# Token-major layernorms and products with transposing transfers, in a whole attention and feed-forward layer

## The chip, the cores and the metric

One Trainium2 chip, all 8 of its cores, with no exchange between them: each core takes one of the 8 sequences of the batch. The metric is the device time in microseconds (us) of the slowest core. On each core TensorE multiplies, VectorE (DVE in the profile) and ScalarE (ACT) work on the results, SyncE (SP) issues most DMAs and GpSimd (POOL) issues the loads that turn float32 weights into bf16.

## The reference, cut to what matters

The input is 8 x 4096 tokens of 1024 float32 values. Per sequence:

```
a   = layernorm(x)                        # first layernorm, no weight or bias
q   = relu(a @ Wq + bq); k = relu(a @ Wk + bk)      # 16 heads of 64
v   = a @ Wv + bv;       u = a @ Wu + bu
kv  = clamp(k^T @ v per head)             # needs every token of the sequence
o   = q @ kv per head
o   = layernorm(o) * ln_w + ln_b          # second layernorm
x1  = x + (u * o) @ Wo + bo
b   = layernorm(x1)                       # third layernorm
h   = gelu(b @ W1'^T + b1); out = x1 + h @ W2'^T + b2
```

W1' and W2' are W1 and W2 plus `scale` times products of rows of b: tokens 1 to 16 of the sequence give one factor for each row and one for each column. These are folded into the weights before the two feed-forward products.

## The kernel before, in words

A core's 4096 tokens are 8 tiles (t) of 512. All matrices are held feature-major: 128 partitions are 128 of the 1024 features, and the 8 groups of features (chunks) of 512 tokens lie side by side. A matmul is 128x128 by 128x512 unless said otherwise; one product of 1024 x 1024 on a tile is 64 of them. The host hands x in and takes the output in that form, transposed.

**Stage 1** runs over the tiles and makes k, v and kv. The order on TensorE is written out in `pe` (L275 to L299): for each of the 4 groups of 128 tokens (u) four products of 8 matmuls (L290), two for k and two for v, and for the group before it `kk` (L220), 8 small matmuls. A sum over features is a sum over partitions here, so the first layernorm of the next tile costs TensorE `stats1` (L209, L212): 8 matmuls for the mean and 8 for the mean of squares against a matrix of 1/1024. ScalarE makes the bf16 copy and its squares (L412, L414) and the reciprocal deviation (L418, L422, L424), VectorE subtracts and multiplies (L591, L602). The result goes to DRAM (L807) for stage 2. The weights of k and v come through GpSimd's DMAs (L853 to L858), the first tile of x, the constants, the biases and the second tile through SyncE's (L796 to L802), in that order.

**Stage 2** runs over the tiles again. `group_order` (L20) lists the groups of TensorE, which take four PSUM banks in turn, so that each group waits for the eviction of the group four before it. In tile t: q of tile t+1 (L326), u of tile t (L335), the mean for the second layernorm (L241), and then a loop of 8 in which an attention group of tile t+1 (L355, its matmul L230), a group of the output projection (L360, "o" below) and the statistics `stats2` (L249) and `stats3` (L257, L259) alternate. `stats3` is the third layernorm's pair of matmuls per chunk. In tiles 2 to 5 there are 64 small matmuls in all (L349), which spread the tokens for the fold over the partitions. In place of q for tile 8 there are the first 8 groups of the feed-forward of tile 0. SyncE loads the stored first layernorm of tile t+2 when u of tile t is done (L817, L818), the x of the next tile (L827), and stores x1 (L828) and the third layernorm (L821).

**Stage 3** is the feed-forward. Of tile 0 the first product (L270) is 256 matmuls, and the second (L383) waits for each weight block's load (L884) and fold on VectorE (L777); for tiles 1 to 7 each tile is 256 matmuls of L270 and 256 of L397 with all weights in place. GpSimd loads the 8 blocks of W1 and the 8 of W2 one after the other (L866 to L884), each behind the wait that frees its memory.

## Time and profile before

| what | value |
|---|---|
| time, median of 3 runs | 1635.82 us (1635.81 to 1636.26) |
| the profiled execution's own time | 1637.14 us |
| its span, slowest core (core 5) | 1635.5 us |
| spans of the 8 cores | 1628.9 to 1635.5 us |
| mean granted TensorE clock per core | 0.997 to 0.999 |
| TensorE busy | 1569.4 us, 96% |
| VectorE busy | 581.8 us, 36% |
| ScalarE busy | 546.1 us, 33% |
| DMA | 147.14 MB, mean 90 GB/s |

The span is the time from the first to the last instruction of the slowest core, and the execution's own time is 1.6 us longer. Matmul durations in the profile overlap, since matmuls are pipelined: the distance from one to the next is what a matmul costs, not its mean duration.

### The profile page before, as it was taken

What the parts mean: (1) busy time and instruction counts of PE and PEld (TensorE: products, weight loads), DVE (VectorE), ACT (ScalarE), POOL (GpSimd) and SP (SyncE); (2) the same over time, 40 slices, a digit from 0 to 9 for tenths busy, and PEclk for the clock granted to TensorE, in tenths of its full rate; (3) what the DMA queues carried; (4) which work ended last, traced back from release to release, by engine and by line L of the source; (5) the groups of instructions that cost most, each with busy time, mean ns of one, the idle gap of its engine ahead of it and who ended that gap; (6) DMA issues with size and microseconds to landing.
All of it is one profiled execution on the core that took longest, in us unless ns stands there. A gap on an engine that the chain in (4) does not pass through costs nothing.

```text
span 1635.5 us, 20564 instructions; the slowest of 8 cores (1628.9 to 1635.5 us)
## 1 busy us (share of the span) xinstructions
PE 1569.4 (96%) x7424; PEld 713.8 (44%) x7424; DVE 581.8 (36%) x921; ACT 546.1 (33%) x834; POOL 12.5 (1%) x27
## 2 busy tenths in 40 slices
PE   2799999999999999998989999999999999999999
PEld 0344444444444444443434444444444444444444
DVE  0665666346666877768660000000100000001001
ACT  2543452246655566554103113023031030130320
POOL 0000000000000000000000000000000000000000
PEclk9999999999999999999999999999999999999999
DMA  9964221523424343658743120110111201201101
GB/s 195 199 155 134 93 78 39 143 54 127 130 77 154 104 155 89 170 150 173 181 89 103 45 84 1 59 71 33 39 58 39 85 5 52 78 0 39 65 14 39
DMA packets 22704, 147.14 MB, mean 90 GB/s; under 512 B 2768, under 2 KB 2768, under 8 KB 11472
## 3 DMA queue, kind: packets, MB, share of 16 engines
q1 hardware_dynamic: 19296, 118.57, 21.7%
q0 software_dynamic: 3312, 27.26, 9.8%
q8 instruction: 63, 1.03, 0.3%
q14 instruction: 33, 0.27, 0.1%
HBM read 122.76 MB, written 50.33 MB: 106 GB/s over the span
## 4 chain that ended last, share of the span: by engine, by line
PE 88%; DMA 9%; issue 1%; DVE 1%; ACT 0%; SPq 0%; DVEq 0%; POOLq 0%; ACTq 0%
PE psum L270 25%; PE psum L397 24%; PE psum L290 14%; PE psum L199 13%; PE psum L360 6%; DMA w<-w2t 5%; DMA ident<-cst_b 2%; DMA w<-w1t 2%; PE psum L249 1%; PE psum L230 1%; PE psum L220 1%; PE psum L241 1%; PE psum L259 1%; PE psum L257 1%; PE psum L212 1%
## 5 line engine op out<-in xcount | busy, mean ns | idle before, releaser
L270 PE MATMUL psum<-l3c,w 128*128 128x512 bf16 x2048 | 447.0, 380 | 6.4 <-ACT h_sb L516 6.4
L516 ACT ACTIVATE h_sb<-psum,cf 128x512 bf16<-128x512 f32 x256 | 175.2, 687 | 654.5 <-PE psum L270 654.4
L397 PE MATMUL psum<-h_sb,w 128*128 128x512 bf16 x1792 | 387.9, 379 | 0.0
L270 PEld LDWEIGHTS psum<-l3c,w 128*128 128x128 bf16 x2048 | 200.8, 98 | 250.4 <-issue 10.9
L791 DVE SCALAR_TENSOR_TENSOR outc<-psum,cf,x_sb 128x512 f32<-128x512 f32 x64 | 47.8, 750 | 731.0 <-PE psum L397 725.4
L397 PEld LDWEIGHTS psum<-h_sb,w 128*128 128x128 bf16 x1792 | 175.3, 98 | 211.4
L290 PE MATMUL psum<-wk_sb,ln 128*128 128x512 bf16 x512 | 119.5, 385 | 20.2 <-DVE ln L602 20.1
L360 PE MATMUL psum<-prod,wo_sb 128*128 128x512 bf16 x512 | 120.8, 379 | 1.2 <-ACT e_sb L555 0.4
L290 PE MATMUL psum<-wv_sb,ln 128*128 128x512 bf16 x512 | 115.7, 379 | 0.0
L199 PE MATMUL psum<-ln,wq_sb 128*128 128x512 bf16 x512 | 114.9, 379 | 0.0
L199 PE MATMUL psum<-ln,wu_sb 128*128 128x512 bf16 x512 | 111.8, 379 | 0.0
L290 PEld LDWEIGHTS psum<-wk_sb,ln 128*128 128x128 bf16 x512 | 50.4, 98 | 84.2 <-issue 25.6
L360 PEld LDWEIGHTS psum<-prod,wo_sb 128*128 128x128 bf16 x512 | 50.0, 98 | 61.7 <-issue 2.8
L199 PEld LDWEIGHTS psum<-ln,wu_sb 128*128 128x128 bf16 x512 | 50.0, 98 | 60.3
L199 PEld LDWEIGHTS psum<-ln,wq_sb 128*128 128x128 bf16 x512 | 50.0, 98 | 57.9
L290 PEld LDWEIGHTS psum<-wv_sb,ln 128*128 128x128 bf16 x512 | 48.8, 98 | 53.1
L714 DVE SCALAR_TENSOR_TENSOR x_sb<-psum,cf,x_sb 128x512 f32<-128x512 f32 x64 | 48.1, 751 | 57.2 <-PE psum L360 57.1
L428 ACT ACTIVATE k_tm<-k_tm 128x1024 bf16<-128x1024 bf16 x32 | 33.8, 1056 | 98.7 <-DVE k_tm L608 98.7
L500 ACT ACTIVATE ub<-psum,cf 128x512 f32<-128x512 f32 x64 | 44.0, 687 | 65.9 <-DVE prod L704 33.5
L383 PE MATMUL psum<-h_sb,w 128*128 128x512 bf16 x256 | 57.7, 387 | 7.1 <-DVE w L777 7.1
L608 DVE TENSOR_TENSOR k_tm<-psum,bc_sb 128x512 bf16<-128x512 f32 x64 | 44.1, 689 | 45.3 <-PE psum L290 45.3
L777 DVE SCALAR_TENSOR_TENSOR w<-e_sb,oddf,w 128x256 bf16<-128x256 bf16 x128 | 51.4, 478 | 22.1 <-DMA w<-w2t 22.1
(75 smaller groups left out, 1011.7 us busy)
## 6 DMA issues: line engine op xcount, KB each, us to landing
x_sb<-xt SPq DMA_DIRECT2D x11, 2048.0 KB, 11.0
x_d<-x_sb SPq DMA_DIRECT2D x8, 2048.0 KB, 15.4
x_sb<-x_d SPq DMA_DIRECT2D x8, 2048.0 KB, 8.6
outT<-outc SPq DMA_DIRECT2D x64, 256.0 KB, 2.0
xa<-xt SPq DMA_DIRECT2D x4, 2048.0 KB, 14.5
ln_d<-ln SPq DMA_DIRECT2D x8, 1024.0 KB, 13.2
ln<-ln_d SPq DMA_DIRECT2D x8, 1024.0 KB, 8.4
w<-w1t POOLq DMA_DIRECT2D x8, 1024.0 KB, 10.1
```

The costliest lines, as they stand in the source:

```text
L199: mm = e.matmul(out, w[:, k * D + j * 128:k * D + (j + 1) * 128], ch(src, k), start=(k == 0), stop=(k == 7), skip_group_check=True)
L270: mm = e.matmul(b, w[:, k * 512 + (jc % 4) * 128:k * 512 + (jc % 4 + 1) * 128], ch(l3c[t % 2], k), start=(k == 0), stop=(k == 7), skip_gro ...
L290: mm = e.matmul(bank(2 + i), ln_a[t % 2][:, k * T + u * 128:k * T + (u + 1) * 128], w[:, half * 4096 + k * 512:half * 4096 + (k + 1) * 512 ...
L360: mm = e.matmul(b, wo_sb[:, k * D + j * 128:k * D + (j + 1) * 128], ch(prod, k), start=(k == 0), stop=(k == 7), skip_group_check=True)
L383: mm = e.matmul(bank(c), w2_sb[jc // 4][:, (jc % 4) * 1024 + c * 128: (jc % 4) * 1024 + (c + 1) * 128], h_sb[:, jc * T:(jc + 1) * T], star ...
L397: mm = e.matmul(bank(c % 4), w2_sb[jc // 4][:, (jc % 4) * 1024 + c * 128: (jc % 4) * 1024 + (c + 1) * 128], h_sb[:, jc * T:(jc + 1) * T], ...
L500: e.activation(ub[n % 3][:], bank(bank_of[("u", t, c)]), AF.Identity, bias=bus[:, c:c + 1]).then_inc(a_u, 1)
L516: e.activation(h_sb[:, jc * T:(jc + 1) * T], bank(bank_of[("h", t, jc)]), AF.Gelu, bias=b1s[:, jc:jc + 1]).then_inc(a_h, 1)
L608: e.tensor_add(k_tm[U % 2][:, half * 512:(half + 1) * 512], bank(2 + half), bc_sb[:, half * 512:(half + 1) * 512]).then_inc(v_k, 1)
L714: e.scalar_tensor_tensor(ch(x1_sb, j), bank(bank_of[("o", t, j)]), bos[:, j:j + 1], ch(x_sb, j), ALU.add, ALU.add).then_inc(v_x1, 1)
L777: e.scalar_tensor_tensor(piece, e2_sb[:, (m * 4 + r) * 256:(m * 4 + r + 1) * 256], oddf[:, kc * 8 + 4 + r:kc * 8 + 5 + r], piece, ALU.mult ...
L791: e.scalar_tensor_tensor(outc[n % 4][:], bank(b), b2s[:, c:c + 1], ch(x1_sb, c), ALU.add, ALU.add).then_inc(v_out, 1)
```

## The change

Three matrices become token-major: 128 partitions are 128 tokens, and a token's 1024 features lie in its row. x and the output are handed over as they are.

- First layernorm: `bn_stats` and `bn_aggr` on VectorE give mean and variance of each token, ScalarE the reciprocal deviation of one column per 128 tokens, VectorE one 128x1024 operation. The result is turned to feature-major: for tile 0 by 32 matmuls of 128 columns against the identity and copies on ScalarE, for tiles 1 to 7 by four transposing DMAs of 128x1024 from SBUF to SBUF, waited for in full before the tile. Stage 2 reads the stored copy with one transposing DMA per tile. `stats1` goes.
- Output projection: the product's own rows stand still and the weights move, so its groups are 128 tokens by 512 features; as many matmuls as before. bo is added to x ahead of it, with four 128x1024 operations per tile. The third layernorm is like the first, its last step on ScalarE (`norm3`), and the feed-forward reads it with one transposing DMA per tile. `stats3` goes, and so do the small matmuls of L349: two DMAs that repeat 4 rows over all partitions take their place.
- Attention groups and the mean of the next tile stand among the u groups.
- Second feed-forward product: token-major too, as many matmuls; b2 is added to x1 ahead of it.
- The loads of k's and v's weights move from GpSimd to SyncE as float32, in halves that ScalarE and VectorE copy to bf16, and tile 0 goes through weight quarter by weight quarter. The blocks of W1 and W2 come in another order, three blocks of W2 ahead of the last three of W1.

The core of the diff, with TensorE's, ScalarE's, VectorE's, SyncE's and GpSimd's parts in that order:

```diff
-        for j in range(8):
-            if t < 7:
-                order.append(("at", t + 1, j))
-            order.append(("o", t, j))
+            if c >= 2 and t < 7:
+                order.append(("at", t + 1, c - 2))
+        if t < 7:
+            order.append(("at", t + 1, 6))
+            order.append(("at", t + 1, 7))
+        for g in range(8):
+            order.append(("o", t, g))
     for jc in range(8, NHC):
...
-        def stats1(n):
-            if n:
...
+        def turned(u):
+            e.wait_ge(v_ln, u + 1)
+            if u >= 2:
+                e.wait_ge(a_tr, 2 * u - 2)
+            for k in range(8):
+                b = (6, 7, 0, 1)[2 * (u % 2) + k // 4]
+                mm = e.matmul(bank(b, (k % 4) * 128, 128), ln_tm[0][:, u * D + k * 128:
+                                                                   u * D + (k + 1) * 128],
+                              ident[:], start=True, stop=True, skip_group_check=True)
+                if k % 4 == 3:
+                    mm.then_inc(p_tr, 1)
...
-        def stats3(t, c):
...
-            e.matmul(bank(3), jm[:], sq3[c % 2][:], start=(c == 0), stop=(c == 7),
-                     skip_group_check=True).then_inc(p_s3, 1)
...
+        def ffn2(b, g, jc, start, stop):
+            u, hf = g // 2, g % 2
+            return e.matmul(bank(b), h_sb[:, jc * T + u * 128:jc * T + (u + 1) * 128],
+                            w2_sb[jc // 4][:, (jc % 4) * D + hf * 512:(jc % 4) * D + (hf + 1) * 512],
...
+        for t in range(1, NT):
+            e.wait_ge(d_tr[t % 2], 64 * ((t + 1) // 2))
...
                 proj(b, wu_sb, ln1[t % 2], c).then_inc(p_u, 1)
+                if t < 7:
+                    if c == 1:
+                        mean2(t + 1)
+                    if c >= 2:
+                        attn(t + 1, c - 2)
+                    if c >= 4:
+                        stats2(t + 1, c - 4)
...
+                u, hf = g // 2, g % 2
                 for k in range(8):
-                    if j == 0:
...
                         e.wait_ge(v_pr, 8 * t + k + 1)
-                    mm = e.matmul(b, wo_sb[:, k * D + j * 128:k * D + (j + 1) * 128],
-                                  ch(prod, k), start=(k == 0), stop=(k == 7),
-                                  skip_group_check=True)
+                    mm = e.matmul(b, prod[:, k * T + u * 128:k * T + (u + 1) * 128],
+                                  wo_sb[:, k * D + hf * 512:k * D + (hf + 1) * 512],
+                                  start=(k == 0), stop=(k == 7), skip_group_check=True)
                 mm.then_inc(p_o, 1)
...
+        def rstd3(t):
+            e.wait_ge(v_m3, 4 * t + 4)
+            if t:
+                e.wait_ge(a_a3, 4 * t)
+                e.wait_ge(v_n3, t)
+            e.activation(rst[:], mv.ap().rearrange("p (u k) -> p u k", k=2)[:, :, 1], AF.Ln,
+                         bias=eps_c).then_inc(a_r3, 1)
+            e.wait_ge(a_r3, 2 * t + 1)
+            e.activation(rst[:], rst[:], AF.Exp, scale=-0.5).then_inc(a_r3, 1)
+        def norm3(t, u):
+            e.wait_ge(v_n3, t + 1)
+            if u == 0 and t:
+                e.wait_ge(d_l3s, 16 * t)
+            e.activation(sub(lnb, u), sub(xr[t % 2], u), AF.Identity, bias=nbt[:, u:u + 1],
+                         scale=rst[:, u:u + 1]).then_inc(a_a3, 1)
...
+        def sums(x, u, hf, s, n):
+            e.bn_stats(out=bn[:, 12 * u + 6 * hf:12 * u + 6 * hf + 6],
+                       in_=x[:, u * D + hf * 512:u * D + (hf + 1) * 512]).then_inc(s, 1)
+        def moments(u, s_in, n, s_out):
+            e.wait_ge(s_in, n)
+            e.bn_aggr(out=mv[:, 2 * u:2 * u + 2],
+                      in_=bn[:, 12 * u:12 * u + 12].rearrange("p (a b) -> p a b", b=6)
+                      ).then_inc(s_out, 1)
...
+        def norm1(t, u):
+            n = 4 * t + u
+            if t >= 2 and u == 0:
+                e.wait_ge(d_ls[t % 2], 16 * (t // 2))
+                if t == 2:
+                    e.wait_ge(p_tr, 8)
+                else:
+                    e.wait_ge(d_tr[t % 2], 64 * ((t - 1) // 2))
+            e.wait_ge(a_r1, 2 * n + 2)
+            e.tensor_scalar(sub(ln_tm[t % 2], u), sub(xa[t % 2], u), mv[:, 2 * u:2 * u + 1],
+                            rst[:, u:u + 1], ALU.subtract, ALU.mult).then_inc(v_ln, 1)
...
+        def add_bo(t, u):
+            if u == 0:
+                e.wait_ge(d_xr[t % 2], 16 * (t // 2 + 1))
+            e.tensor_add(sub(xr[t % 2], u), sub(xr[t % 2], u), bo_b[:]).then_inc(v_xb, 1)
+        def residual(t, g):
+            n = 8 * t + g
+            u, hf = g // 2, g % 2
+            e.wait_ge(p_o, n + 1)
+            e.wait_ge(v_xb, 4 * t + u + 1)
+            x = xr[t % 2][:, u * D + hf * 512:u * D + (hf + 1) * 512]
+            e.tensor_add(x, bank(bank_of[("o", t, g)]), x).then_inc(v_x1, 1)
+            if g == 0 and t:
+                e.wait_ge(v_m3, 4 * t)
+            e.wait_ge(v_x1, n + 1)
+            sums(xr[t % 2], u, hf, v_b3, n)
+            if hf:
+                if u == 0 and t:
+                    e.wait_ge(a_r3, 2 * t)
+                    e.wait_ge(v_n3, t)
+                moments(u, v_b3, n + 1, v_m3)
+        def shift3(t):
+            e.wait_ge(a_r3, 2 * t + 2)
+            if t:
+                e.wait_ge(a_a3, 4 * t)
+            e.scalar_tensor_tensor(nbt[:], mv.ap().rearrange("p (u k) -> p u k", k=2)[:, :, 0],
+                                   -1.0, rst[:], ALU.mult, ALU.mult).then_inc(v_n3, 1)
...
+        for u in range(4):
+            e.dma_start(out=sub(xa[0], u), in_=x_d[0][u * 128:(u + 1) * 128, :]).then_inc(d_xp[u], 16)
+            if u == 0:
+                e.dma_start(out=ident[:], in_=cb_d).then_inc(d_id, 16)
+        def load_w(i):
+            for h in (0, 1):
+                e.dma_start(out=stage[i % 2][:, h * 2048:(h + 1) * 2048],
+                            in_=wkv_d[i][:, h * 2048:(h + 1) * 2048]).then_inc(d_st[i % 2][h], 16)
+        load_w(0)
+        e.dma_start(out=bc_sb[:, 0:1024], in_=bc_d[:, 0:1024]).then_inc(d_bk, 16)
+        load_w(1)
+        e.dma_start(out=rows_sb(xa[1]), in_=rows(x_d[1])).then_inc(d_xa[1], 16)
+        e.dma_start(out=bc_sb[:, 1024:2048], in_=bc_d[:, 1024:2048]).then_inc(d_bv, 16)
+        e.wait_ge(a_cw, 1)
+        e.wait_ge(v_cw, 1)
+        load_w(2)
+        e.wait_ge(a_cw, 2)
+        e.wait_ge(v_cw, 2)
+        load_w(3)
         e.dma_start(out=cf[:], in_=cf_d).then_inc(d_cst, 16)
-        e.dma_start(out=ident[:], in_=cb_d).then_inc(d_cst, 16)
-        e.dma_start(out=bc_sb[:], in_=bc_d).then_inc(d_bc, 16)
-        e.dma_start(out=xa[1][:], in_=xt_d[1]).then_inc(d_xa[1], 16)
+            e.wait_ge(v_ln, 4 * t + 4)
+            if t:
+                if t >= 2:
+                    e.wait_ge(p_kv, 16 * (t - 1))
+                for u in range(4):
+                    e.dma_start(out=chunks(ln1[t % 2])[:, :, u * 128:(u + 1) * 128],
+                                in_=sub(ln_tm[t % 2], u), transpose=True).then_inc(d_tr[t % 2], 16)
...
-        e.dma_start(out=ln1[0][:], in_=ln1_d[0]).then_inc(d_l1[0], 16)
+        e.dma_start(out=chunks(ln1[0]), in_=ln1_d[0], transpose=True).then_inc(d_l1[0], 16)
...
         for t in range(NT):
             if t + 2 < NT:
                 e.wait_ge(p_u, 8 * t + 8)
-                e.dma_start(out=ln1[t % 2][:], in_=ln1_d[t + 2]).then_inc(d_l1[t % 2], 16)
-            if t:
-                e.wait_ge(v_a3, 8 * t)
-                e.dma_start(out=ln3_d[t - 1], in_=lnb[:]).then_inc(d_l3s, 16)
-            if t == 6:
+                e.dma_start(out=chunks(ln1[t % 2]), in_=ln1_d[t + 2],
+                            transpose=True).then_inc(d_l1[t % 2], 16)
+            if t == 1:
                 e.wait_ge(d_l3s, 16)
-                e.dma_start(out=l3c[0][:], in_=ln3_d[0]).then_inc(d_l3[0], 16)
-            e.wait_ge(v_x1, 8 * t + 8)
-            if t < 7:
-                e.dma_start(out=x_sb[:], in_=xt_d[t + 1]).then_inc(d_xb, 16)
-            e.dma_start(out=x1_d[t], in_=x1_sb[:]).then_inc(d_x1s, 16)
-        e.wait_ge(v_a3, 64)
-        e.dma_start(out=ln3_d[7], in_=lnb[:]).then_inc(d_l3s, 16)
-        e.wait_ge(d_x1s, 128)
-        e.dma_start(out=x1_sb[:], in_=x1_d[0]).then_inc(d_x1l, 16)
+                for dst, lo, s in ((e1_sb, 1, d_e1), (e2_raw, 9, d_e2)):
+                    e.dma_start(out=subs(dst), in_=ln3_d[0][lo:lo + 7:2, :].unsqueeze(0).to_broadcast(
+                        [128, 4, D])).then_inc(s, 16)
+            if t == 2:
+                e.wait_ge(a_e2, 4)
+                e.dma_start(out=chunks(l3c[0]), in_=ln3_d[0], transpose=True).then_inc(d_l3[0], 16)
+            e.wait_ge(v_b3, 8 * t + 8)
+            e.dma_start(out=rows(x1_d[t]), in_=rows_sb(xr[t % 2])).then_inc(d_x1s[t % 2], 16)
+            e.wait_ge(a_a3, 4 * t + 4)
+            e.dma_start(out=rows(ln3_d[t]), in_=rows_sb(lnb)).then_inc(d_l3s, 16)
+            if t + 2 < NT:
+                e.wait_ge(d_x1s[t % 2], 16 * (t // 2 + 1))
+                e.dma_start(out=rows_sb(xr[t % 2]), in_=rows(x_d[t + 2])).then_inc(d_xr[t % 2], 16)
+        e.wait_ge(v_z2, 64)
+        e.dma_start(out=b2b[:], in_=bc_d[:, 3072:4096]).then_inc(d_b2, 16)
+        e.wait_ge(d_x1s[0], 64)
+        e.wait_ge(d_x1s[1], 64)
+        e.dma_start(out=rows_sb(x1_sb), in_=rows(x1_d[0])).then_inc(d_x1l, 16)
         e.wait_ge(v_f1, 64)
-        e.wait_ge(d_l3s, 128)
-        e.dma_start(out=l3c[1][:], in_=ln3_d[1]).then_inc(d_l3[1], 16)
+        e.dma_start(out=chunks(l3c[1]), in_=ln3_d[1], transpose=True).then_inc(d_l3[1], 16)
...
         e.wait_ge(p_kv, 128)
+        e.wait_ge(d_w["wo"], 16)
+        for b in range(3):
+            e.wait_ge(d_w1[b], 16)
+        e.wait_ge(p_q, 64)
+        for b in (3, 4):
+            e.dma_start(out=w1_sb[b][:], in_=w1_d[b]).then_inc(d_w1[b], 16)
+            e.wait_ge(d_w1[b], 16)
+        e.wait_ge(p_u, 56)
+        e.dma_start(out=w2_sb[0][:], in_=w2_d[0]).then_inc(d_w2[0], 16)
+        e.wait_ge(d_w2[0], 16)
+        e.wait_ge(d_x1s[0], 64)
+        e.wait_ge(a_a3, 28)
+        e.dma_start(out=w2_sb[4][:], in_=w2_d[4]).then_inc(d_w2[4], 16)
+        e.wait_ge(d_w2[4], 16)
+        e.dma_start(out=w2_sb[5][:], in_=w2_d[5]).then_inc(d_w2[5], 16)
+        e.wait_ge(p_u, 64)
+        for b in (5, 6, 7):
+            e.dma_start(out=w1_sb[b][:], in_=w1_d[b]).then_inc(d_w1[b], 16)
+            e.wait_ge(d_w1[b], 16)
+        e.wait_ge(v_pr, 64)
+        e.dma_start(out=w2_sb[6][:], in_=w2_d[6]).then_inc(d_w2[6], 16)
+        e.wait_ge(p_o, 64)
+        for b in (1, 2, 3):
+            e.wait_ge(d_w2[b], 16)
+        e.wait_ge(d_l3s, 128)
+        e.dma_start(out=w2_sb[7][:], in_=w2_d[7]).then_inc(d_w2[7], 16)
```

## Rows read from the trace of the kernel before

**Rows 1.** The page's part 1: busy time, share of the span, instructions.

```profile
PE 1569.4 (96%) x7424; PEld 713.8 (44%) x7424; DVE 581.8 (36%) x921; ACT 546.1 (33%) x834; POOL 12.5 (1%) x27
```

**Rows 2.** The page's part 4: the chain that ended last, by engine.

```profile
PE 88%; DMA 9%; issue 1%; DVE 1%; ACT 0%; SPq 0%; DVEq 0%; POOLq 0%; ACTq 0%
```

**Rows 3.** The chain in order of time (start us, us, what), stages 1 and 3.

```profile
98.85 3.45 PE psum L290 x16
...
131.72 3.45 PE psum L290 x16
...
858.34 55.25 PE psum L270 x256
```

**Rows 4.** TensorE's groups: operands, count, busy us, mean ns, idle before.

```profile
L212 PE MATMUL psum<-sq,jm 128*128 128x512 bf16 x64 | 25.9, 405 | 1.1
...
L257 PE MATMUL psum<-xb,jm 128*128 128x512 bf16 x64 | 24.3, 379 | 0.0
...
L349 PE MATMUL psum<-ident,lnc 128*128 128x128 bf16 x64 | 4.2, 219 | 0.0
```

**Rows 5.** The chain in order of time: first o group of tiles 0 to 3.

```profile
367.70 1.73 PE psum L360 x8
...
417.77 1.73 PE psum L360 x8
...
469.78 1.89 PE psum L360 x8
...
521.95 1.89 PE psum L360 x8
```

**Rows 6.** The chain in order of time, around the weight loads.

```profile
696.41 1.85 PE psum L270 x8
...
727.94 10.33 DMA w<-w1t
...
838.68 8.89 DMA w<-w2t
...
849.59 8.75 PE psum L383 x32
```

**Rows 7.** The DMA view of 0 to 88 us: total, and one issue.

```profile
DMA packets 2307, 16.89 MB, mean 192 GB/s; under 512 B 512, under 2 KB 512, under 8 KB 1024
...
wk_sb<-wk POOLq DMA_DIRECT2D x2, 1024.0 KB, 22.8
```

**Rows 8.** The timeline: the wait for the first tile's statistics.

```profile
42.84 0.60 ACT L418 ACTIVATE rs<-psum 128x512 f32<-128x512 f32 x1 [12.09 <-DMA ident<-cst_b]
```

**Rows 9.** The DMA view from 858 us: packets, MB, share; us to landing.

```profile
q1 hardware_dynamic: 10944, 36.71, 12.9%
...
l3c<-ln_d SPq DMA_DIRECT2D x5, 1024.0 KB, 4.8
```

**Rows 10.** The page's part 3: SyncE's queue over the whole span.

```profile
q1 hardware_dynamic: 19296, 118.57, 21.7%
```

**Rows 11.** The DMA view of 390 to 690 us: one issue by KB, us to landing.

```profile
ln<-ln_d SPq DMA_DIRECT2D x5, 1024.0 KB, 8.5
```

**Rows 12.** Groups of VectorE and ScalarE, as Rows 4.

```profile
L714 DVE SCALAR_TENSOR_TENSOR x_sb<-psum,cf,x_sb 128x512 f32<-128x512 f32 x64 | 48.1, 751 | 57.2 <-PE psum L360 57.1
...
L608 DVE TENSOR_TENSOR k_tm<-psum,bc_sb 128x512 bf16<-128x512 f32 x64 | 44.1, 689 | 45.3 <-PE psum L290 45.3
...
L718 DVE SCALAR_TENSOR_TENSOR w<-e_sb,oddf,w 128x512 bf16<-128x512 bf16 x64 | 43.4, 745 | 0.0
...
L777 DVE SCALAR_TENSOR_TENSOR w<-e_sb,oddf,w 128x256 bf16<-128x256 bf16 x128 | 51.4, 478 | 22.1 <-DMA w<-w2t 22.1
...
L428 ACT ACTIVATE k_tm<-k_tm 128x1024 bf16<-128x1024 bf16 x32 | 33.8, 1056 | 98.7 <-DVE k_tm L608 98.7
...
L641 DVE TENSOR_SCALAR kva<-kva 128x512 f32<-128x512 f32 x1 | 0.4, 428 | 3.1 <-ACT kva L462 3.1
```

More of the change, by code:

```diff
@@ L363, in pe @@
                 mm.then_inc(p_o, 1)
[L364 to L373 removed]
+                if t < 7 and g < 4:
+                    stats2(t + 1, g + 4)
+        for jc in range(8, NHC):
             ffn1(0, jc)
@@ L520, in act @@
             evict_q(0, j)
+        mean2(0)
         for t in range(NT):
-            def next_q(j):
-                evict_q(t + 1, j) if t < 7 else evict_h(0, j)
+            if t:
+                rstd3(t - 1)
+            for j in range(8):
+                if t == 0:
+                    square2(0, j)
+                if t < 7:
+                    evict_q(t + 1, j)
+                else:
+                    evict_h(0, j)
+                if t and 1 <= j <= 4:
+                    norm3(t - 1, j - 1)
@@ L620, in dve @@
-        for c in range(8):
-            apply1(0, c)
-        e.wait_ge(d_bc, 16)
-        for t in range(NT):
-            more = t < 7
+        sums1(0, 0)
+        for u in range(1, 4):
+            sums1(0, u)
+            norm1(0, u - 1)
+        norm1(0, 3)
+        for i in range(4):
+            cast_w(i)
+            if i == 0:
+                e.wait_ge(d_bk, 16)
+            if i == 2:
+                e.wait_ge(d_bv, 16)
+            for u in range(4):
+                evict(u, i, 2 + u, 4 * i + u + 1)
+                if i == 2:
+                    if u:
+                        norm1(1, u - 1)
+                    sums1(1, u)
+                if i == 3 and u == 0:
+                    norm1(1, 3)
@@ new lines, in dve @@
+            if t == 0:
+                e.wait_ge(d_bo, 16)
+            for u in range(4):
+                add_bo(t, u)
+            for c in range(8):
+                if t < 7 and c >= 2:
+                    center(t + 1, c - 2)
+                gate(t, c)
+            if t < 7:
+                center(t + 1, 6)
+                center(t + 1, 7)
+            if t == 3:
+                e.wait_ge(d_l3[0], 16)
+                e.tensor_copy(oddf.ap().rearrange("p (k i) -> p k i", i=8),
+                              chunks(l3c[0])[:, :, 2:17:2]).then_inc(v_odd, 1)
@@ L937, in _host_layout @@
     }
-    return [dict(common, xt=xt[i]) for i in range(8)]
+    return [dict(common, x=np.ascontiguousarray(xs[i])) for i in range(8)]
 def kernel(**inputs):
```

730 lines of the change are left out of this document (304 added, 426 removed).

## The prediction, made before the changed kernel was run

> **What bounds the kernel now.** I read the page's busy times first: TensorE is busy for 1569.4 of 1635.5 us, VectorE and ScalarE for about a third each [rows 1]. The chain of waits agrees: 88% of it is TensorE, 9% DMA [rows 2]. So the count of matmuls is what the kernel pays for, and DMA matters in two places, the start and the end of stage 2. What one matmul costs I take from the chain: 256 in 55.25 us, 0.2158 us each [rows 3]. Stage 1 repeats every 131.72 - 98.85 = 32.87 us [rows 3]. That is 128 products (27.6), 16 statistics matmuls (3.45) and four `kk` (the remaining 1.8), so nothing else ends last there. In stage 2 the first o group starts at 367.70, 417.77, 469.78 and 521.95 [rows 5]: a period of 50.07, which is 232 matmuls, and from tile 2 on about 52.1, with L349 in it.
>
> **The matmuls that go.** (1) `stats1` of tiles 1 to 7: 7 x 16 x 0.2158 = 24.2 us, all on the chain; tile 0's stands in the start, below. (2) `stats3`: 8 x 16 x 0.2158 = 27.6 us (64 of L257, as many of L259) [rows 4]. (3) L349 in tiles 2 to 5: 52.1 - 50.07 = 2.1 us a tile, of which 0.9 are its matmuls and the rest the wait for the banks that ScalarE empties: 4 x 2.1 = 8.4 us [rows 4, 5]. Against them stand 32 matmuls of 128 columns at the start. The two products that change sides have the same number of 128x512 matmuls: nothing. Sum: 60.2 us.
>
> **The start.** Tile 1's products begin at 98.85 less 3.45, 3.45, 0.45 and 3.45, at 88.05 us [rows 3]. The first tile loses most where it waits until 42.84 for a small constant that stands behind large transfers [rows 8]. In the first 88 us the DMAs wrote 16.9 MB at 192 GB/s [rows 7], but the six MB-sized loads with conversion (wk, wv, and wq and wu of 2 MB) read twice what they write, 8.4 MB more, so 25.3 MB were read, 287 GB/s. After the change, 13.6 MB (x 4.2, weights 8.4, biases 1.0) must land before the last weight quarter can be copied: 47 us at 287 GB/s, 71 if only 192 are to be had. VectorE is later than that: the third quarter is ready at about 45, and during it VectorE has four evictions (0.69), the statistics (8 x 0.69) and three normalisations of tile 1, some 14 us, then its half of the copy, 2.2 us: the fourth quarter starts at 61, and the statistics' last normalisation ends at 65. The transposing DMAs of tile 1 follow, some 13 us beside the load of wq: tile 1 begins at 78. Gain 10 us, between 18 and a loss of 2. That counts a 128x1024 VectorE operation at 0.9 to 1.4 us, twice L641 and L608 [rows 12].
>
> **The end of stage 2.** From the first feed-forward group at 696.41 to tile 1 at 858.34 there are 161.9 us for 660 matmuls, 142.4 us; 19.5 are lost, and the chain there is weight loads without a gap: W1's block 5 at 727.94, the last block of W2 at 838.68, one after the other at 8 to 15 us each [rows 6]. The change puts three of these eleven loads ahead of the point that releases W1's block 5. The other eight take some 76 us, while TensorE then has 13.8 + 41.4 + 55.2 = 110 us of work. What is late next is VectorE: residuals with folds of block 4 (18 us), folds of blocks 5 to 7 (24 x 0.745) [rows 12], then the 51 us of L777 [rows 12]: the last is done at 88, and its block is wanted at 103. So nothing is late but table loads and the wait for the statistics on ScalarE, 4 us. Gain 15.5 (5 to 19).
>
> **The transposing DMAs.** No row of before shows one. Below, it costs no less than a plain load of the same MB alone: 4.8 us [rows 9]. Above, a token's run that lands in one chunk is 128 bf16, 256 bytes; if each were a packet at the 0.147 us of an average packet now (12.9% of 16 engines x 777 us / 10944 packets), 4096 of them on 16 engines take 37.6 us [rows 9]. I take 10 us a MB, twice the lower end: packets of 6.1 KB take 0.294 us (21.7% of 16 x 1635.5 / 19296) [rows 10] and those of 3.4 KB 0.147, so the bytes set the price and no fixed part shows, and the load that now stands in this place takes 8.5 us beside a store [rows 11]. It is the value on which most depends. In stage 1 the last normalisation of the next tile stands on VectorE behind the k evictions of the third token group, that is 2 x 7.35 + 3.45 + 0.69 + 1.2 = 20.1 us into a tile of 29.4: there are 9.2 us left. With issue and semaphore the transfer takes 10.5, so TensorE stands still for 1.3 us in each of 6 tiles, 8 us, and for some 6 more where wu and wo are loaded beside it. In SyncE's queue the x load for two tiles on and the store of the copy stand behind it; both have 20 us. In stage 2 the load is issued when u is done and wanted after the o groups: 64 + 4 matmuls, 14.7 us (before: 21.6). At 10 us it is hidden. In stage 3 a load has 55 us or more: nothing at any of these values.
>
> **What is added beside TensorE.** In tiles 3 to 6 VectorE has per tile: 8 each of scaling and gate (0.75), centering and residual (0.69), `bn_stats` (between 0.43 and 0.75 by L641 and L714; I take 0.65), fold (0.745); four additions of bo (1.4) and small ones (1.0) [rows 12]: 41 us of a period of 216 x 0.2158 = 46.6. In the o groups it has 2.2 us for each 1.73 of TensorE and is 4 us late at their end, which the four banks and the q groups take up. ScalarE's reciprocal deviation now stands in its queue ahead of the q evictions: it waits until 19 us after the first o group, and TensorE's fifth q group, which needs the first q bank, is at 21.6. That holds by 1.5 us. The last gate of a tile ends about when o's last operand is wanted: 0.5 us a tile, 3.5. In tile 1 ScalarE waits in order for the two DMAs that repeat rows, and then has 8 operations of 1.06 [rows 12] ahead of the same q evictions: ready at 28 instead of 21.6, 6 us (0 to 15) once. `norm3`, four operations of 1.1 to 1.2, stands between q evictions and keeps 1 us ahead of the banks. The b2 additions have a stage that is idle on VectorE: nothing.
>
> **Sum.** 60.2 + 10 + 15.5 = 85.7 gained, 8 + 6 + 3.5 + 6 = 23.5 given back: 62 us. The profiled execution took 1637.1 (its span 1635.5 and 1.6 around), which makes 1575; it is 1.3 above the median of the runs, so the forecast is 1574 us, 3.8% faster. Own range 1550 to 1605.
>
> **Rivals.** (A) *Slow transposing.* If a MB takes T us, stage 1 stands still for T - 9.2 before each of 7 tiles (T1's start included) and stage 2 for T - 14.7 at 7 loads. The gain without these, 76 us, is used up at 14T - 167 = 76, T = 17.4. At T = 25 the loss is 183 and the time 1636 - 76 + 183 = 1743 us; at 37.6 it is near 1920. For it: the short runs of 256 bytes, and that each of its two windows is shorter than what the plain loads have now. Against: nothing in the trace, where a 1 MB load is 4.8 to 8.5 us. Beside this stands a figure of the Trainium skill, "VectorE: DVE Perf Modes", The three transpose paths: 1309 ns for one 128x128 by DMA; a MB holds 32 of these, and my estimate from that page, if they did not overlap, is 42 us. (B) *As quick as a copy.* T = 5 to 6 beside others: no stall in stage 1, tile 1 begins some 6 us sooner, and the time is 1574 - 14 - 6 = 1554 us. The Trainium skill says this of the chip ("Advanced Engine Details and Errata", X-Bar Transpose (TRN2)): transposing DMAs are as fast as regular ones; and "DMA: Bandwidth & Descriptors", Latency and other measured facts, has 261 GB/s for one kernel, 4 us a MB. No row here can tell A from B. (C) *VectorE becomes the bound in stage 2.* If `bn_stats` costs 1.4 us, or the waits of the dependent trio residual, `bn_stats`, `bn_aggr` add as much, its tile is 47 us and it is late by 8 to 10 us after the o groups: 3 to 5 us in each of 5 tiles, 1595 us. Against it: all 512-column operations here take 0.43 to 0.75. (D) *The weight loads still end last*, since they share the DMA with larger stores and the third layernorm's: the 15.5 are not gained, 1590 us. (E) *Little comes of it*: T near 17 makes the time 1635.
>
> **Chances.** Forecast 0.34, B 0.20, C 0.13, D 0.07, A 0.23, E 0.03. A is the one with the long tail, from 1640 on. The range 1545 to 1710 leaves out about 6% below (B with every other term at its good end) and 12% above (A with T over 23). A measurement of this kernel can tell 0.2%, 3.3 us, from no change: faster 0.74, same 0.03, slower 0.23.
>
> **What would show it.** The distance between the first products of two tiles in stage 1: 29.4 if the transfers are hidden, 30.7 by my sum, 45 by A, with TensorE's wait put down to the transposing DMA. The median time to landing of the transposing issues is T itself. The period of the first o groups: 46.6, or more with a wait for the load of the copy (A) or for VectorE (C). Tile 1's products at 78. No W2 load in the chain after 800 us, and no gap over 2 us in the second product of tile 0. From there on, 110.5 us per tile as now: if stage 3 changes, I am wrong about the swapped operands. The forecast falls if T is over 13, or if ScalarE's waits in order (rstd ahead of q, the repeated rows) cost more than 15 us in all.

## The result, and the profile after

The changed kernel takes 1598.4 us (median of 4 runs, 1596.9 to 1599.7) where the kernel before took 1635.8: a ratio of 0.977, 95% interval [0.975, 0.979]. It is 2.3% faster. The forecast was 1574; the time lies inside its own range (1550 to 1605), 24 us later than the forecast. The profiled execution took 1599.65 us, its span on core 0 is 1597.9, and the eight cores lie between 1583.8 and 1597.9. On another chip the same kernel ran at 1597.0 us (0.977 [0.975, 0.978]). In some executions of any kernel a few cores run at a lower clock and later; these are left out of the times below, except where a line gives their clock.

The page after, parts 1 to 3 (as [rows 1] and [rows 10]): busy time by engine, granted TensorE clock over 40 slices, the two large DMA queues.

```profile
PE 1516.1 (95%) x7136; PEld 689.9 (43%) x7136; DVE 598.2 (37%) x949; ACT 426.5 (27%) x644; POOL 10.4 (1%) x23
...
PEclk9779999999989999999999999999999999999999
...
q1 hardware_dynamic: 133296, 137.44, 30.4%
q0 software_dynamic: 2736, 23.07, 8.6%
```

TensorE has 288 instructions fewer and is busy for 53 us less than in [rows 1]; the span is 37.6 shorter. So some 16 us of what the matmuls gave went into new idle time. Two things are new: the clock row has two sevens in slices 2 and 3 (40 to 120 us) and an eight in slice 12 (439 to 479 us), where before it had nines throughout, and SyncE's queue has seven times as many packets [rows 10].

The chain of waits after (start us, us, what) shows where the time went. Stage 1, the first start of tile 1:

```profile
60.66 3.59 PE psum L249 x8
...
65.83 1.43 SPq L869
...
67.30 9.99 SPq L869
...
78.69 18.89 DMA ln<-ln_tm
...
97.82 13.26 PE psum L249 x48
```

The eight matmuls of tile 0 that the chain passes through end at 64.2; TensorE has work of tile 0 until 73.2 and then stands idle for 24.7 us, as its timeline shows (idle time and what ended it in brackets):

```profile
97.82 2.72 PE L249 MATMUL psum<-wk_sb,ln 128*128 128x512 bf16 x6 [24.66 <-DMA ln<-ln_tm]
```

From 65.83 SyncE issues four transposing transfers (256 KB each), of which one holds it for 9.99 us, and the last lands 18.89 us after its issue, at 97.58: 32 us for a MB. Tile 1 begins at 97.82, against 88.05 before [rows 3]. In stage 2 the first o groups of tiles 0 to 3, and what stands between tiles 1 and 2, in the same chain:

```profile
308.35 13.83 PE psum L227 x64
...
353.55 2.36 DVE xr L745 x2
...
367.95 1.89 PE psum L389 x8
...
413.94 6.12 SPq L885
...
420.74 20.92 DMA e_raw<-ln_d
...
442.85 3.36 ACT e_sb L594 x3
...
474.89 1.89 PE psum L389 x8
...
615.91 1.89 PE psum L389 x8
...
662.92 1.90 PE psum L389 x8
```

The last two are 47.01 us apart; in [rows 5] tile 2 to 3 is 52.17. But tile 0 takes 59.6 us from its first q group to its first o group, with two additions of bo on VectorE (L745) in the chain, and tile 1 to tile 2 takes about 60: TensorE waits there for ScalarE, which waits for the DMA that repeats rows (`e_raw`), which SyncE issued behind a transposing load that held its queue for 6.12 us. The end of stage 2 and stage 3, still the chain:

```profile
706.43 11.31 DMA w<-w1t
...
718.27 9.44 DMA w<-w1t
...
728.23 13.88 DMA w<-w1t
...
755.96 6.09 DVE w L818 x16
...
765.59 55.41 PE psum L304 x256
821.01 9.06 PE psum L296 x42
```

Only three W1 loads and VectorE's folds are left of the row of loads that [rows 6] began; no W2 load is in it. Tile 1 of stage 3 begins at 821.01 (before: 858.34 [rows 3]), and from there on a tile takes 110.5 us as before.

### The profile page after: what moved, and what is told of

Its sections match the earlier page's. It is cut to its first block, busy times and chain, and to the rows that moved or that the text cites. A ratio compares the mean times of both kernels' runs of the same rounds, so it can differ in the third digit from the quotient of the medians.

```text
span 1597.9 us, 19421 instructions; the slowest of 8 cores (1583.8 to 1597.9 us)
## 1 busy us (share of the span) xinstructions
PE 1516.1 (95%) x7136; PEld 689.9 (43%) x7136; DVE 598.2 (37%) x949; ACT 426.5 (27%) x644; POOL 10.4 (1%) x23
## 4 chain that ended last, share of the span: by engine, by line
PE 87%; DMA 5%; DVE 4%; SPq 2%; issue 1%; ACT 1%; DVEq 0%; ACTq 0%; POOLq 0%
PE psum L304 28%; PE psum L296 25%; PE psum L227 13%; PE psum L249 13%; PE psum L389 4%; DMA w<-w1t 2%; DMA ln<-ln_tm 2%; DMA e_raw<-ln_d 1%; DVE w L818 1%; SPq L869 1%; PE psum L277 1%; PE psum L285 1%; PE psum L268 1%; DVE bn L609 1%; PE psum L258 1%
## 5 line engine op out<-in xcount | busy, mean ns | idle before, releaser
L304 PE MATMUL psum<-w,h_sb 128*128 128x512 bf16 x2048 | 443.3, 379 | 1.2 <-DVE w L818 1.2
L304 PEld LDWEIGHTS psum<-w,h_sb 128*128 128x128 bf16 x2048 | 200.3, 98 | 243.1 <-issue 1.7
L836 DVE TENSOR_TENSOR outc<-psum,x_sb 128x512 f32<-128x512 f32 x64 | 43.7, 691 | 645.1 <-PE psum L304 642.0
L249 PE MATMUL psum<-wv_sb,ln 128*128 128x512 bf16 x512 | 119.6, 389 | 11.4 <-DVE wv_sb L658 7.3
L227 PE MATMUL psum<-ln,wu_sb 128*128 128x512 bf16 x512 | 120.0, 382 | 0.0
L389 PE MATMUL psum<-wo_sb,prod 128*128 128x512 bf16 x512 | 116.5, 379 | 2.0 <-ACT ub L514 1.6
L389 PEld LDWEIGHTS psum<-wo_sb,prod 128*128 128x128 bf16 x512 | 50.1, 98 | 63.7 <-issue 5.7
L649 DVE TENSOR_TENSOR v_tm<-psum,bc_sb 128x512 bf16<-128x512 f32 x64 | 44.2, 691 | 56.5 <-PE psum L249 56.5
L721 DVE TENSOR_TENSOR xc<-psum,mu 128x512 bf16<-128x512 f32 x64 | 43.5, 690 | 57.5 <-PE psum L268 46.1
L825 DVE TENSOR_TENSOR x_sb<-x_sb,b2b 128x1024 f32<-128x1024 f32 x32 | 37.1, 1220 | 67.1 <-DMA x_sb<-x_d 67.1
## 6 DMA issues: line engine op xcount, KB each, us to landing
stage<-wkv SPq DMA_DIRECT2D x8, 1024.0 KB, 15.8
x_sb<-x SPq DMA_DIRECT2D x4, 2048.0 KB, 13.8
```

What stands on the lines that cost most here:

```text
L227: mm = e.matmul(out, w[:, k * D + j * 128:k * D + (j + 1) * 128], ch(src, k), start=(k == 0), stop=(k == 7), skip_group_check=True)
L249: mm = e.matmul(bank(b), ln1[t % 2][:, k * T + u * 128:k * T + (u + 1) * 128], w[:, hf * 4096 + k * 512:hf * 4096 + (k + 1) * 512], start= ...
L304: return e.matmul(bank(b), h_sb[:, jc * T + u * 128:jc * T + (u + 1) * 128], w2_sb[jc // 4][:, (jc % 4) * D + hf * 512:(jc % 4) * D + (hf ...
L389: mm = e.matmul(b, prod[:, k * T + u * 128:k * T + (u + 1) * 128], wo_sb[:, k * D + hf * 512:k * D + (hf + 1) * 512], start=(k == 0), stop ...
L649: e.tensor_add(v_tm[U % 4][:, h * 512:(h + 1) * 512], bank(b), bc_sb[:, 1024 + h * 512:1536 + h * 512]).then_inc(v_v, 1)
L721: e.tensor_sub(ch(xc2, j), bank(bank_of[("at", t, j)]), mu2[:]).then_inc(v_at, 1)
```

## The experiments

Three causes are supposed for the missing 24 us: tile 1's transposing transfers starve beside the weight loads at the start, about 20 us (experiment 2); the repeated rows in tile 1 of stage 2 cost 13 (experiment 3); VectorE's order in tile 0 of stage 2 costs 5 (experiment 4). Rival to all: transposing is slow by itself, wherever it stands. Theories A, B and C below are each experiment's own, as its expectation names them.

**1. The same kernel** (`a0_same`, beside experiments 2 to 4, on one chip). Expected:

> The changed kernel once more, unedited, as the yardstick for the kernels run beside it on this chip. Every theory expects 1597 to 1600 us, a ratio of 0.977 to the kernel before, and tile 1 of stage 1 to begin near 98 us.

Measured: 1597.0 us (1596.3 to 1598.3). Its reading repeats: tile 1 begins at 91 to 98 us on its eight cores.

**2. Weight loads later.** wq, wu and wo each wait until the next tile's transposing transfers have landed:

```diff
+        e.wait_ge(d_tr[1], 64)
         e.dma_start(out=wq_sb[:], in_=wq_d).then_inc(d_w["wq"], 16)
         e.wait_ge(d_w["wq"], 16)
+        e.wait_ge(d_tr[0], 64)
         e.dma_start(out=wu_sb[:], in_=wu_d).then_inc(d_w["wu"], 16)
         e.wait_ge(d_w["wu"], 16)
+        e.wait_ge(d_tr[1], 128)
         e.dma_start(out=wo_sb[:], in_=wo_d).then_inc(d_w["wo"], 16)
```

> The loads of wq, wu and wo are each held back until the transposing transfers of tile 1, 2 and 3 have landed. Theory A (those transfers' small packets share the DMA engines with GpSimd's large ones, packet by packet, and starve: they took 32 us from first issue to last landing beside wq and wu, against 9 to 10 us for the later tiles): tile 1 begins near 76 us in place of 98, and the clock that was granted at 0.64 there recovers sooner, so 1575 to 1578 us. Theory B (the first transposing transfers are slow by themselves, whatever runs beside them): tile 1 still begins near 98 us and the time stays within 2 us of 1598. Theory C (the bottleneck only moves: wq, loaded beside x and the store of the copy, holds those up): tile 1 at 76, but tile 2 or 3 waits for its transfers by 10 us or more, 1588 us.

Measured: 1570.8 us (1570.1 to 1572.8), ratio 0.961 [0.960, 0.963]. The timeline of SyncE (start us, us, operation) and the chain of this kernel:

```profile
66.67 5.39 SPq L869 DMA_TRANSPOSE ln<-ln_tm  x4
...
70.70 3.76 DMA ln<-ln_tm
...
74.71 10.52 PE psum L249 x48
```

and the same timeline of the changed kernel:

```profile
65.83 14.20 SPq L869 DMA_TRANSPOSE ln<-ln_tm  x4
```

The same four transfers, without weight loads beside them, hold SyncE for 5.4 us and have landed after 7.8; tile 1 begins at 72 to 75 us on the eight cores, instead of 91 to 98. Theory A holds, and the transposing is not slow by itself. The gain, 26.1 us against the same kernel on the same chip, is more than the shift of some 23: the clock comes back sooner. The windows view (stretch, its length, PE busy, PEld, DVE, ACT, POOL, granted clock, DMA share, GB/s), this kernel first, then the changed one:

```profile
61.00:98.00 37.00, 34.80 (x184) 16.50 (x185) 20.00 (x34) 5.16 (x11) 0.66 (x1) 0.92 0.81 172
98.00:128.00 30.00, 30.00 (x164) 14.62 (x163) 19.43 (x33) 6.21 (x12) 0.53 (x1) 1.00 1.00 220
```

```profile
61.00:98.00 37.00, 11.40 (x65) 5.47 (x64) 3.49 (x5) 0.00 (x0) 1.56 (x3) 0.64 0.98 155
98.00:128.00 30.00, 30.00 (x145) 13.70 (x144) 17.84 (x30) 6.22 (x12) 0.00 (x0) 0.91 0.88 198
```

While TensorE stood idle for 26 of 37 us its granted clock fell to 0.64, between its levels of 1.2 and 2.4 GHz, and it worked on at 0.91 in the next 30 us: its first 48 matmuls took 13.26 us there, where this kernel's took 10.52. The gap costs some 3 us more than its own length.

**3. Repeated rows later.** ScalarE does its eight operations on the repeated rows one tile later:

```diff
-            if t == 1:
+            if t == 2:
                 e.wait_ge(d_e1, 16)
```

> ScalarE's eight operations on the repeated rows, with their two waits, stand at the end of tile 2 instead of tile 1 in its queue; the two DMAs are issued as before. Theory A (the 13 us that tile 1 of stage 2 takes over the others are ScalarE waiting in order for these DMAs ahead of the reciprocal deviation and the q evictions): the distance from the first o group of tile 1 to that of tile 2 falls from 60 to 47 us, 1585 us. Theory B (it is the transfer of the stored copy, issued just ahead, that is late): 59 to 60 us and no gain. In between: the eight operations themselves now hold tile 2 up by some us, 1588 to 1590 us.

Measured: 1587.6 us (1586.7 to 1588.4), ratio 0.971 [0.969, 0.973], 9.4 us gained. Its chain has the first o groups of tiles 1 to 3 at

```profile
414.86 1.89 PE psum L389 x8
...
461.87 1.89 PE psum L389 x8
...
508.88 1.89 PE psum L389 x8
```

47.0 apart, on all eight cores. In the changed kernel tile 1 to 2 takes 51.7 to 59.9 us, core by core, so the stall is 5 to 13 us; the slowest core of that profile has the 13, the slowest of experiment 1 has 11. Theory A holds, with less gained than its 12 to 13.

**4. The bo additions earlier.** In tile 0 VectorE adds bo between the centerings, ahead of the scalings and gates, not behind them:

```diff
+        e.wait_ge(d_bo, 16)
         for j in range(8):
             center(0, j)
+            if j % 2:
+                add_bo(0, j // 2)
...
-            if t == 0:
-                e.wait_ge(d_bo, 16)
-            for u in range(4):
-                add_bo(t, u)
+            if t:
+                for u in range(4):
+                    add_bo(t, u)
```

> The four additions of bo for tile 0 stand among the centerings that precede tile 0, where VectorE waits for TensorE anyway. Theory A (in tile 0 nothing covers them: VectorE starts its scaling only at 353 us, and the u groups wait for it through three buffers and four banks): their 4.9 us come off the path, q of tile 0 to the first o group falls from 59.6 to about 55 us, 1593.5 us. Rival B (the wait there is for the attention groups that now share the banks with u, not for VectorE's sum of work): less than 1.5 us of gain.

Measured: 1591.1 us (1590.2 to 1591.3), ratio 0.973 [0.971, 0.975], 5.9 us gained. On every core the first q group to the first o group takes 54.1 us instead of 59.6 (58 on one). Theory A holds: 5.5 us.

**5. Plain pieces in stage 1.** The transfers of stage 1 are plain, in the same 256-byte runs; k, v and kv of tiles 1 to 7 then come from unturned data.

```diff
-   in_=sub(ln_tm[t % 2], u), transpose=True).then_inc(d_tr[t % 2], 16)
+   in_=sub(ln_tm[t % 2], u).rearrange("p (k s) -> p k s", s=128)).then_inc(d_tr[t % 2], 16)
```

> In stage 1 the four transposing transfers per tile are plain ones of the same MB and the same 256-byte runs, from SBUF to SBUF, so k, v and kv of tiles 1 to 7 are made of unturned data. Theory A (small packets starve beside GpSimd's large ones, turning has no share in it): the four still take some 30 us for tile 1, which begins at 95 to 100 us, and 8 to 10 us for later tiles; 1595 to 1600 us. Theory B (turning is the cost): tile 1's take about 10 us even beside wq, it begins near 78 us, and the time is 1573 to 1578 us.

Measured: 1593.2 us (1591.5 to 1595.8), ratio 0.973 [0.972, 0.975]. Tile 1 begins at 78 to 83 us. The chain:

```profile
68.21 9.81 SPq L869
...
78.07 4.36 DMA ln<-ln_tm
...
106.23 9.49 SPq L869
...
118.71 4.18 DMA ln<-ln_tm
```

Neither theory holds alone. From first issue (66.66) to landing (82.43) it takes 16 us beside the weight loads (13.8 to 15.8 on the eight cores), where turning took 32 (28.6 to 31.8). From tile 3 on, with no weight loads beside them, plain pieces took 6.6 to 8.3 us and turned ones 7.1 to 10.1. So the weight loads hold up both, plain pieces by some 8 us and turned ones by over 20; one issue is held for nearly 10 us in both kernels. And some 15 us saved at tile 1 became 5 at the end, since tile 2, now earlier, is caught by the next weight loads in turn (the third and fourth line), for about 8 us.

**6. Plain everywhere.** The loads of the normed copies in stages 2 and 3 are plain too, so all products take unturned data.

```diff
-        e.dma_start(out=chunks(ln1[0]), in_=ln1_d[0], transpose=True).then_inc(d_l1[0], 16)
+        e.dma_start(out=subs(ln1[0]), in_=rows(ln1_d[0])).then_inc(d_l1[0], 16)
```

> The kernel of the plain pieces in stage 1, and the transposing transfers of the first and third layernorm from DRAM (stages 2 and 3) made plain ones of 2 KB runs as well; products of stages 2 and 3 then take unturned data. Theory A (in stages 2 and 3 the transposing transfers lie beside TensorE's work and cost nothing, except where one is issued ahead of tile 1's repeated rows): period of a tile 47.0 us in stage 2 and 110.5 us in stage 3 as now, distance from tile 1 to tile 2 of stage 2 some 3 to 5 us shorter because the 1 MB transfer holds SyncE's queue for less time ahead of them; 1588 to 1592 us against 1593 with the plain pieces alone. Theory B (turning slows the queues or TensorE's reads there): periods shorter by 0.5 us or more each, 1585 or below.

Measured: 1589.8 us in the one execution with all cores at a mean clock of 0.985 or more, 0.972 of the kernel before on that chip, where plain pieces in stage 1 alone have 0.973 on another chip: the times do not separate the two kernels. In two further executions, 1606.0 and 1617.3, two and four cores had a mean clock near 0.97; the traces are of the second, where the clock was lower in stage 1 (0.85 for core 0 from 98 to 320 us) and 0.99 in stage 2. The period of stage 2 is 47.0 on every core and 110.5 in stage 3: turning costs TensorE nothing there. The stall at tile 1's repeated rows is 0.7 to 9 us instead of 5.5 to 11 in experiment 5 (medians 2.7 and 8.3), and the load ahead of them in SyncE's queue now holds it for 0.4 us, not 4 to 6. Theory A holds.

**7. Matmuls put back.**

```diff
+                for d in (2, 3):
+                    e.matmul(bank(d), jm[:], wo_sb[:, 0:512], start=True, stop=True,
+                             skip_group_check=True)
```

> Two further 128x512 matmuls (with the statistics' ones matrix as weights, into two free banks) ahead of each token group's output product in stage 2: 128 matmuls in all, as many as the kernel before spent on the sums of the third layernorm, the outputs not used. Theory A (the removed matmuls stood wholly on TensorE's path, 0.216 us each): 128 x 0.216 = 27.6 us longer than the changed kernel, 1598.4 + 27.6 = 1626, the period of a stage-2 tile 47.0 + 8 x 0.216 x 2 = 50.5 us; the kernel before has 51.5. Theory B (part of stage 2's period is set by waits on the engines behind the o products, so that matmuls there are partly free): less than 15 us longer, period below 49.

Measured: 1614.7 and 1617.7 us in the two executions in which every core had a mean clock of 0.984 or more, so 16 to 19 us longer than the changed kernel (which ran on other chips) and not 27.6. In seven more, 1634.4 to 1639.6 us, two to four cores had 0.97 (last section). The chain of core 3 (span 1602.8; in the changed kernel 1588.2):

```profile
362.97 1.73 PE psum L392 x8
...
413.33 1.73 PE psum L392 x8
...
463.68 1.73 PE psum L392 x8
```

The period is 50.35 us, 3.35 more for 16 matmuls, 0.21 each: theory A's price. But tile 1 to 2 is 50.35 as well, where this core had 53.7: the repeated rows have time to land behind the added work, and the stall of 6.7 us is gone, as on three more cores (on the other four 1.5 to 6.3 us of it are left). The last tile's 3.4 us vanish too, in front of the W1 loads that end last there. So a matmul on the path is worth 0.216 us, and next to a wait that absorbs it nothing; the forecast's 27.6 for `stats3` were gained in the matmuls, and a part came back as a longer wait for the repeated rows.

**8. The old order of the feed-forward weight loads** in the changed kernel, twice (on two chips):

```diff
-W2ORDER = (0, 4, 5, 6, 1, 2, 3, 7)
+W2ORDER = (0, 1, 2, 3, 4, 5, 6, 7)
```

and GpSimd's queue again loads all of W1, then all of W2.

> GpSimd loads the 8 blocks of W1 and then the 8 of W2 in order of their number again, and tile 0's second product takes them in that order; all else is the changed kernel. Theory A, of the prediction (with eleven loads behind the release of W1's block 5 the last W2 block is late, as it was before): the chain runs through the W2 loads again and the time rises by 8 to 16 us, 1605 to 1613 us. Theory B (the loads were only just late, and the traffic that is gone now would let them through): within 2 us of 1597.

> The changed kernel with the first kernel's order of the feed-forward weight loads, a second time, for its interval. Theory A (without the new order the loads would be last at the end of stage 2): 1605 to 1620 us, tile 1 of stage 3 starting 7 to 20 us later than in the changed kernel, the chain of waits through the W2 loads. Theory B (the new order is worth nothing): 1597 to 1600 us.

Measured: 1631.6 us (median of seven, 1619.2 to 1641.4; three more took 1650 to 1656), ratio 0.997 [0.994, 1.000]; the second time 1637.8 to 1663.4, 1.010 [0.998, 1.022], of which some 20 us can be the clock of four cores there (last section). So without the new order nearly the whole gain is lost: theory A, but well beyond its upper end. In the first profile, on core 1 (span 1621.5), GpSimd's queue waits 42.95 us for one W2 load; SyncE's timeline and the DMA queues from 736 to 779 us say why:

```profile
725.03 33.89 SPq L908 DMA_TRANSPOSE l3c<-ln_d  x1
759.01 21.60 SPq L914 DMA_TRANSPOSE l3c<-ln_d  x1
```

```profile
DMA packets 5181, 3.09 MB, mean 72 GB/s; under 512 B 4858, under 2 KB 4858, under 8 KB 5052
...
q1 hardware_dynamic: 5036, 2.02, 109.4%
```

Two transposing loads in packets of some 400 bytes fill all DMA engines at 72 GB/s, and the weight load beside them takes 42.95 us.

**9. The old order, all transfers plain** (experiments 8 and 6 together), to test that:

```diff
-                e.dma_start(out=chunks(l3c[t % 2]), in_=ln3_d[t + 2],
-                            transpose=True).then_inc(d_l3[t % 2], 16)
+                e.dma_start(out=subs(l3c[t % 2]), in_=rows(ln3_d[t + 2])).then_inc(d_l3[t % 2], 16)
```

> The first kernel's order of the feed-forward weight loads, and every transposing transfer made a plain one. With the old order and transposing transfers, the second W2 load, which runs beside the transposing load of tile 1's third layernorm copy, took 22 to 43 us where the other W2 loads take about 8.5. Theory A (the turning, in packets of some 400 bytes, is what starves the weight load): that load takes 10 to 17 us here, the two copies land in under 20 us, the chain through the W2 loads is 10 to 25 us shorter on the slow cores, and the spans of undisturbed cores lie between 1585 and 1598 us. Theory B (the MB-sized transfers of the kernel and of the other cores meet here anyway): that load still takes over 20 us and the spans stay at 1600 us or above.

Measured: 1606.3 us (two runs, 1604.9 and 1607.8), ratio 0.982 [0.979, 0.985]; cores from 1589.9 to 1605.9. The second W2 load on the slowest core, in its chain:

```profile
733.90 15.35 DMA w<-w2t
749.78 12.75 DMA w<-w2t
763.06 8.50 DMA w<-w2t
```

Over the eight cores that second load (the middle row) takes 10.6 to 15.3 us, where it took 14.1 to 58.3 in experiment 8, over 22 on three cores. Theory A holds for the load: the turning starves it, and the slowest core sets the kernel's time. Two of its other marks are missed: the first of the two copies still lands after 19.7 to 30.5 us, and two cores lie above 1598. With plain transfers the order of the loads is worth 1606.3 - 1589.8 = 16.5 us; with transposing ones 1631.6 - 1598.4 = 33.

**10. Experiments 2, 3 and 4 together.**

```diff
+        e.wait_ge(d_tr[1], 64)
...
-            if t == 1:
+            if t == 2:
...
+                add_bo(0, j // 2)
```

> The three edits tried singly (weight loads behind the transposing transfers, operations on the repeated rows one tile later, bo added to tile 0's x early) in one kernel. Singly they gave 26.1, 9.4 and 5.9 us against 1597.0. Theory A (they lie at three separate points of one chain): they add up, 1555 to 1557 us. Theory B (two of them shift the same wait): 1560 us or more.

Measured: 1557.2, 1557.8 and 1562.4 us, ratio 0.952 [0.950, 0.954]. The three gains add up to within some 2 us in two of the executions (26.1 + 9.4 + 5.9 = 41.4, which from 1597.0 makes 1555.6; the kernel before took 2.6 us longer on this chip than on that of experiments 1 to 4). They are separate losses.

**11. The same, and tile 1's statistics one weight quarter earlier.**

```diff
-                if i == 2:
+                if i == 1:
                     if u:
                         norm1(1, u - 1)
                     sums1(1, u)
```

> As the three edits together, and in the start VectorE does the statistics and normalisations of tile 1 during the second weight quarter, where it is busy for 5 of 15 us, instead of the third. Theory A (tile 1's normalisations are the path to tile 1, through the transposing transfers): tile 1 begins when tile 0's own products and kk are done, near 69 us in place of 75, 1550 us. Theory B: the third quarter's copy on VectorE is now 3 to 5 us late and the transfers, now beside the loads of the third and fourth quarter on the same queue, are slow: tile 1 near 75 us again, 1556 us or more.

Measured: 1555.6 us (1555.1 to 1557.9), ratio 0.950 [0.949, 0.952], 5.0% faster than the kernel before and the fastest here. On the slowest core the transfers are issued at 48.58, but tile 1 begins at 73.79, no sooner than in experiment 2: the path to it is now the last weight quarter (VectorE's copy of wv), not the transfer. On five of the eight cores it begins at 68 to 71, as theory A had it; the three others set the time, so B's 1556.

## Why the prediction was right or wrong

The forecast's stages against the chain of core 0, in us (tile 0's 54.6 is what the other terms leave of its sum):

| stretch | forecast | measured | difference |
|---|---|---|---|
| start of tile 1 | 78 | 97.8 | +19.8 |
| rest of stage 1 | 219.8 | 210.5 | -9.3 |
| tile 0, q to o | 54.6 | 59.6 | +5.0 |
| tile 1 to tile 2 | 53.1 | 60 | +6.9 |
| tiles 2 to 6 | 47.1 each | 47.0 each | 0 |
| last o start to tile 1 of stage 3 | 156 | 158.1 | +2.1 |

They add up to 24.5, the whole miss. That the time lies inside the stated range is in part luck: 9.3 us of the miss at the start were made good by an allowance of 14 us for stalls that did not come, and without that the time would have been some 1608, outside the range.

- **Matmuls that go (60.2).** Right: TensorE's 53 us less busy time and a period of 47.0 agree, at 0.216 each. Experiment 7 adds what the sum ignored: beside a wait a matmul has no price.
- **The start: the step that failed.** "The transposing DMAs of tile 1 follow, some 13 us beside the load of wq": 32 us. VectorE's part was right, the normalisation ending at 65.8 (forecast 65). The 13 was the forecast's price of a MB with a third added, and only wq was counted beside it. The forecast asked what a MB costs, and should have asked what stands in the DMA engines' other queue at that moment, and how its pieces are sized: wq and then wu were loaded there without a gap from 60.8 to 96.5, almost until the transfers landed. Between 60 and 98 us GpSimd's queue had 288 packets and 71.9% of the DMA time, SyncE's 4337 packets and 23.1%. Instead of a gain of 10 there was a loss of 10, outside the bounds given (18 to -2).
- **Stalls in stage 1 (14).** Over-sized: from tile 2 on the MB from SBUF landed 7.3 to 9.7 us after its first issue, and TensorE stood still for it once, for 0.4 us. What wu and wo cost had been paid ahead of tile 1. Of the 4.7 over 205.8 (7 tiles of 29.4), 2.9 are the clock of tile 1's first 48 matmuls.
- **T, 10 us a MB.** From DRAM it measured 6.1 to 8.5 us in stage 2 and 5.8 to 7.5 in stage 3, nearest to rival B. But for the two copies at the end of stage 1 it was near 16, and for one at the end of stage 2, beside two weight loads, 27.2, up to 70.8 with the old order: rival A's price, in places where it is hidden in the changed kernel. Most of the 27.2 comes of the place, since a plain copy there took 21 to 25 us (experiment 6). T isn't a number but depends on the neighbour. By the Trainium skill ("Advanced Engine Details and Errata", X-Bar Transpose (TRN2)) transposing DMAs are as fast as regular ones: the traces nearly agree where nothing else runs, some 6.1 us against 5.1 to 5.9 for the plain copy in the same place in stage 3 (experiment 6), and not at all beside large packets, 32 us against 16.
- **VectorE in tile 0.** Missed by 5 us: the sum for VectorE stood in tiles 3 to 6 only, and the order in tile 0 was not worked through, where four additions (1.2 each) stand ahead of gates.
- **Repeated rows (6, from 0 to 15).** The mechanism was right, the size off: up to 13 us, since the DMA was issued behind a transposing load and took 20.9.
- **Gates, 0.5 a tile.** Right in size: 47.0 against 46.6. Rival C did not come: a `bn_stats` took 0.69 us, near the 0.65 assumed.
- **End of stage 2 (15.5).** Right as a term: 2 us off, no W2 load in the chain, so not rival D, and 16.5 in experiment 9. With transposing transfers the old order costs 33, which the forecast didn't see.
- **Stage 3.** Right: 110.5 a tile with the operands swapped.

## What to carry to other kernels

When a transfer in small pieces (a transposing one above all) comes onto the path, ask first which large transfers share the DMA engines at that moment: here the same MB took 7.8 us alone and 32 beside weight loads, and holding those loads back by three waits gained 26 us. Price a transfer, and every removed matmul, at the place where it stands and not by a rate, since beside a wait a matmul saved is worth nothing. And work through the order of each engine for the first tiles by themselves; the steady tiles were forecast to 0.1 us, and the miss lay in tiles 0 and 1 of stages 1 and 2.

## What the runs showed of the hardware that was not expected

- A transposing transfer holds its issuing queue: 1.3 us for 256 KB out of SBUF when the DMA engines are free (four in 5.39), 4 to 7 for 1 MB from DRAM in stage 2, 10 to 25 at the ends of stages 1 and 2, 44.3 at worst (experiment 8); a plain load of 1 MB from DRAM holds it 0.4 (experiment 6). A plain transfer in 256-byte pieces can be held as long, 9.81 us beside a weight load (experiment 5).
- Starving goes both ways: small packets behind large ones in stage 1 (32 us for a MB), and a weight load of 1 MB (8.3 us otherwise) slowed to 58.3 at worst beside two transposing loads. The Trainium skill ("DMA: Bandwidth & Descriptors", Queues, rings and completion order) has each DMA engine go round its queues one packet at a time, a packet being typically some 9 to 17 descriptors. Between 60 and 98 us, 15 small packets of the trace went by for each large one (4337 to 288); no run here shows how what the trace counts relates to the page's packets and descriptors.
- On one chip some pairs of neighbouring cores ran stage 1 at a clock of 0.8 and were 20 us later by its end, in most executions there of the kernels of experiments 6, 7 and the second of 8. In ten of thirteen executions of the kernel before on that chip every core had a mean clock of 0.996 or more. The windows view of cores 1 and 2 for the second kernel of experiment 8:

```profile
98.00:230.00 132.00, 132.00 (x720) 64.25 (x719) 89.93 (x152) 28.98 (x58) 0.00 (x0) 1.00 0.56 151
98.00:230.00 132.00, 132.00 (x587) 58.93 (x585) 74.43 (x124) 23.81 (x47) 0.00 (x0) 0.81 0.47 125
```

Both are busy throughout and one does 133 matmuls fewer. What sets this off stays open.
